# A column norm's second pass moved from VectorE to ScalarE and GpSimd, with a longer turn of slots, in a four-lane pipeline

## The chip, the cores and the metric

The kernel runs on one core of a Trainium2 chip. The metric is the device time of one execution in microseconds. The kernel before took 944.07 us (median of 3 runs, 943.11 to 945.72). Engines are called by the names of the profile: PE (TensorE, PEld its weight load), DVE (VectorE), ACT (ScalarE), POOL (GpSimd), SP (SyncE).

## What is computed

Four layers run one after another over 16 sequences of 256 tokens by 256 features (S = D = 256). The change touches the first two and the norm that opens the third:

```python
# layer 0, for each sequence; scale and shift come from a small conditioning net
out = silu(scale * layer_norm(x, gamma, beta) + shift)    # mean and variance over (S, D) together
out = out @ W_in + b_in
out = silu(scale * layer_norm(out, gamma, beta) + shift)
x = out @ W_out + b_out + x
# layer 1, routed: each sequence takes one of three small networks (c = 0, 1, 2)
out = {0: gelu(x @ w1_nr + b1) @ w2_nr + b2, 1: the same with the tsr weights,
       2: gelu(gelu(x @ w1_sr + b1) @ w2_sr + b2) @ w3_sr + b3}[c]
x = layer_norm_per_token(x + out) * gamma1 + beta1
# layer 2 begins with
x = layer_norm_per_token(x) * (1 + ada_scale) + ada_shift
# then attention with 16 heads, feed forward, and layer 3, a rotation of pairs
```

## The kernel before

The program has four stages with a barrier between them: `conditioning` (small nets, weights in), `first_layers` (layers 0 and 1 and the norm above), `attention` and `feed_forward`. The change lies in `first_layers` alone.

`first_layers` keeps all 16 sequences in flight through four lanes. A lane has its own tiles (`x`, `v`, `y`, `f`, `x1`, `x2`, `z`, `st` for column statistics) and two banks of PSUM. The work on one sequence is cut into 41 stages (`X_IN` to `NEXT_ADA`), and a table `SLOT` gives each stage a slot. `run_stages` walks the slots; in each slot it goes over the lanes 0 to 3 and, in a lane, over the stages that fall there. Lane l runs a quarter of a turn behind lane l-1, and a lane starts its next sequence one turn (`TURN_SLOTS`) after its last. All five engines walk the same table, and each issues only the stages that are its own. **A slot is an order and has no length**: what it sets is which instruction stands ahead of which in an engine's queue, and every queue is worked strictly in order. Dependences between engines are semaphores.

A quarter turn (11 slots before) is called a period here: one sequence enters and one leaves in it. p is the number of the sequence that enters, [p-1] a stage's work on the sequence before it. In one period DVE issues, in this order before the change:

- `X_IN`[p] (L666, statistics of x), `SUM_STATS`[p-4] (L643), `X_AGGR`[p] (L671), `X_SQUARE`[p] (L676, a column operation), `SUM_AGGR`[p-4] (L650)
- `X1`[p-2] (L707, waits for the product with W_out), `NORM0`[p] (L681, mean from PE)
- `Y_STATS`[p-1] (L666, waits for ACT's `Y`), `Y_AGGR`, `NORM0_VAR`[p] (L686, a column operation), `Y_SQUARE`[p-1] (L676)
- `NORM0_U`[p]: the column v+eps (L692, it releases POOL's reciprocal root) and (x - mean) * gamma over 128x512 (L695, x in PSUM); `SUM_VAR`[p-4] (L655, and L637 twice)
- `NORM1`[p-1] (L681), `NORM1_VAR`[p-1] (L686), `NORM0_V`[p] (L701: times the root, plus beta), `X2`[p-4] (L741 twice, waits for POOL's `RSTD2`)
- `NORM1_U`[p-1] (L692, L695 with y in SBUF), `STATS3`[p-4], `NORM1_V`[p-1] (L701), `AGGR3`, `VAR3`[p-4] (L655, L637 twice on `z`), `SUM`[p-3] (L715)

ACT issues in a period: `GELU`[p-3] (L585), `Y`[p-1] (L599, product with W_in out of PSUM), `GELU2`[p-3], `X1_COPY`[p-2] (L604), `SILU0`[p] (L578), `NEXT_ADA` (a DMA, L624), `SILU1`[p-1] (L578). Silu and Gelu need different tables, so there are two table loads a period.

POOL issues: `RSTD3`[p-5] (L759), `X_IN`[p] (L770, `xb` = x + b_out), `X3`[p-5] (L791 twice: z times the root; L794: plus a row), `X1_T`[p-2] (L780, `xs` = x1 + a bias row), `NORM0_U`[p] (L759, the root), `RSTD2`[p-4] (L759), `NORM1_U`[p-1] (L759).

PE issues the transposes (L507), the column means (L540, `X_MEAN` and `Y_MEAN`), `Y_MM`, `HIDDEN_MM` and `HIDDEN2_MM` (L515), `OUT0` and `OUT1` (L524). Loads of the next x go out on SP and wait for `xT`, `in0` and `xb` of the lane's last sequence.

Of the kernel before, what the change touches and what calls it, by code (L numbers as in the profile page):

```python
# [19 lines left out]
ALU = mybir.AluOpType  # L20
# [7 lines left out]
TC = S // P  # L28
# [7 lines left out]
HD = D // NH  # L36
LANES = 2
LANES_A = 4
TURN_SLOTS = 44


SLOT = (0, 1, 1, 2, 2, 3, 5, 7, 7, 10, 14, 14, 14, 15, 17, 18, 18, 19, 20, 20, 22, 24, 26, 28, 30, 33, 36,
        37, 40, 43, 44, 45, 49, 51, 51, 52, 53, 54, 55, 56, 63)
EPS = 1e-5
TWO_PI = 2.0 * np.pi

# [353 lines left out]
def flat(tile):  # L400
    return tile[:, :, :].rearrange("p c s -> p (c s)")


def first_layers(nc, a, t, ps, ada):
# [37 lines left out]
    with ExitStack() as ctx:  # L442
# [130 lines left out]
        @block.scalar  # L573
        def _(act):
            def silu(l, i, done):

                for c in range(DC):
                    last = act.activation(f[l][:, c, :], v[l][:, c, :], ACT.Silu,  # L578
                                          scale=t["scale0"][:, c, bass.ds(LANES_A * i + l, 1)],
                                          bias=t["shift0"][:, c, bass.ds(LANES_A * i + l, 1)])  # L580
                last.then_inc(s[done], 1)

            def gelus(l, bias, chunks, done):
                for m in range(chunks):
                    last = act.activation(f[l][:, m, :], bank(l, (MA, MB)[m // 2])[:, (m % 2) * S:(m % 2 + 1) * S],  # L585
                                          ACT.Gelu, bias=vecs[:, VEC[bias] + m:VEC[bias] + m + 1])
                last.then_inc(done, 1)

            def stage(st_, i, l):
                n = LANES_A * i + (l + 1)  # L590

                if st_ in (SILU0, SILU1):
                    j = 0 if st_ == SILU0 else 1
                    wait_apart(act, s[f"v{j}"], n)
                    silu(l, i, f"s{j}")
                elif st_ == Y:
                    act.wait_ge(s["y_mm"], n)
                    for c in range(DC):
                        last = act.activation(y[l][:, c, :], bank(l, MA)[:, c * S:(c + 1) * S], ACT.Identity,  # L599
                                              bias=vecs[:, VEC["L0_b_in"] + c:VEC["L0_b_in"] + c + 1])  # L600
                    last.then_inc(s["y"], 1)
                elif st_ == X1_COPY:
                    act.wait_ge(s["x1T"], n)
                    act.activation(f[l][:, 0:DC, :].rearrange("p c s -> p (c s)"), bank(l, XT),  # L604
                                   ACT.Copy).then_inc(s["x1_copy"], 1)
                elif st_ == GELU:
                    def hidden(way):
                        act.wait_ge(s["g_mm"], n)
                        gelus(l, HIDDEN[way][1], HIDDEN[way][2], s["g"])
                    by_route(act, act.value_load(t["cond"][0:1, bass.ds(LANES_A * i + l, 1)]), hidden)  # L610
                elif st_ == GELU2:
                    def hidden2(way):
                        act.wait_ge(r["g2_mm"][l], i + 1)
                        if way == 2:
                            gelus(l, "sr_b2", DC, r["g2"][l])
                        else:
                            act.sem_inc(r["g2"][l], 1)
                    by_route(act, act.value_load(t["cond"][0:1, bass.ds(LANES_A * i + l, 1)]), hidden2)

                elif st_ == NEXT_ADA:  # L620

                    if not isinstance(i, int) or i + 1 < TURNS:
                        wait_apart(act, s["x3"], n)
                        act.dma_start(flat(adab[l]), ada[LANES_A * i + (l + LANES_A)].partition_broadcast(P)).then_inc(ada_in[l], 16)  # L624

            run_stages(act, stage)

        @block.vector
        def _(dve):
            def after(l, i, j):  # L630

                wait_apart(dve, own[l], OWN * i + j)
# [24 lines left out]
            def stage(st_, i, l):  # L657
# [9 lines left out]
                elif st_ in (X_AGGR, Y_AGGR):  # L667

                    j = 0 if st_ == X_AGGR else 1
                    after(l, i, 5 * j + 1)  # L670
                    dve.bn_aggr(st[l][:, j, 0:2], bn[l][:, 0, :]).then_inc(own[l], 1)  # L671
                elif st_ in (X_SQUARE, Y_SQUARE):

                    j = 0 if st_ == X_SQUARE else 1
                    after(l, i, 5 * j + 2)
                    dve.scalar_tensor_tensor(st[l][:, j, 1:2], st[l][:, j, 0:1], st[l][:, j, 0:1],  # L676
                                             st[l][:, j, 1:2], ALU.mult, ALU.add).then_inc(s[f"in{j}"], 1)
                elif st_ in (NORM0, NORM1):
                    j = 0 if st_ == NORM0 else 1
                    dve.wait_ge(s[f"stat_mm{j}"], n)  # L680
# [76 lines left out]
        def _(pool):  # L757
# [6 lines left out]
            def stage(st_, i, l):  # L764
                n = LANES_A * i + (l + 1)

                if st_ == X_IN:

                    pool.wait_ge(x_in[l], 16 * i + 16)
                    pool.tensor_tensor(xb[l][:, :, :], x[l][:, :, :], row("b_out"), ALU.add).then_inc(s["xb"], 1)  # L770
                elif st_ in (NORM0_U, NORM1_U):
                    j = 0 if st_ == NORM0_U else 1
                    pool.wait_ge(s[f"ve{j}"], n)
                    rsqrt(l, st[l][:, j, 6:7], st[l][:, j, 5:6], 1, f"rstd{j}")
                elif st_ == X1_T:
                    route = pool.value_load(t["cond"][0:1, bass.ds(LANES_A * i + l, 1)])

                    def add_bias(way):
                        pool.wait_ge(s["x1"], n)
                        pool.tensor_tensor(xs[l][:, :, :], x1[l][:, :, :], row(OUTER[way][1]), ALU.add).then_inc(s["xb2"], 1)  # L780
                    by_route(pool, route, add_bias)
                elif st_ in (RSTD2, RSTD3):
                    j = 0 if st_ == RSTD2 else 1
                    pool.wait_ge(s[f"ve{j + 2}"], n)
                    rsqrt(l, rs[l][:, j, :], rv[l][:, j, :], TC, f"rstd{j + 2}")
                elif st_ == X3:

# [827 lines left out]
```

## Time and profile before

| | before |
|---|---|
| median of 3 runs | 944.07 us |
| profiled execution | 943.05 us, of which 941.3 us span |
| `first_layers` | about 35.8 to 265.9 us of the span |
| `attention`, `feed_forward` | from 267 us to the end |
| mean granted TensorE clock | 0.94 |

Times in the rows are microseconds from the start of the span. A line of the timeline has the start, the duration, the engine, the line of the code, the operation with its tiles, and in brackets the idle time of that engine just before it with what ended it. Instructions on DVE and ACT overlap a little at their ends (the next starts some 0.1 us before the last one's end is recorded), so a sum is made of starts and not of durations. A row of groups gives the count, the busy time in all, the mean of one in ns, and the idle time before with what ended it.

### The profile page before, as it was taken

The page shows a single profiled execution, that of the slowest core. Times are in us where ns is not written, and L with a number is a line of the kernel's source. Part 1 is how long each engine was busy: PE and PEld are TensorE (multiplying, and loading weights), DVE is VectorE, ACT ScalarE, POOL GpSimd, SP SyncE. Part 2 cuts the span into 40 slices and gives each one's busy share as a digit, 9 for nine tenths or more (in the row PEclk, how much of TensorE's full clock was granted, in tenths as well). Part 3 has the DMA queues.
Part 4 walks back from the last instruction along what each step waited for, and adds up shares of the span by engine and source line. Part 5 has one row for each costly group of instructions (what it writes and reads, how often), then busy time and mean ns, then how long its engine had stood idle before and what let it go on. Part 6 is the DMA issues. An engine that isn't in the chain of part 4 may idle for free. (4 is left out here: it accounts for less than half of the span.)

```text
span 941.3 us, 20923 instructions
## 1 busy us (share of the span) xinstructions
PE 793.2 (84%) x5813; PEld 667.0 (71%) x5814; DVE 642.8 (68%) x2184; ACT 600.6 (64%) x1282; POOL 593.4 (63%) x464
## 2 busy tenths in 40 slices
PE   3669878879737787998989889988988799999996
PEld 2658667667535566777667677766765699999996
DVE  4367998998726476888768778777876545555542
ACT  2036555556316586898868788887877556666662
POOL 1134665666576586878877787887872256666653
PEclk9589989899968899999989999999999799999999
DMA  8610111000049988999998999999980000000000
GB/s 280 192 34 21 39 46 42 25 24 24 13 156 268 270 229 254 273 275 273 286 263 249 260 278 267 273 272 278 267 251 2 1 23 22 23 22 22 22 17 28
DMA packets 125761, 137.99 MB, mean 147 GB/s; under 512 B 12748, under 2 KB 115060, under 8 KB 125588
## 3 DMA queue, kind: packets, MB, share of 16 engines
q1 hardware_dynamic: 123668, 133.26, 48.7%
q10 hardware_dynamic: 1728, 3.15, 1.0%
q0 software_dynamic: 320, 1.05, 0.3%
q8 instruction: 21, 0.34, 0.2%
q14 instruction: 24, 0.20, 0.1%
HBM read 112.48 MB, written 21.00 MB: 142 GB/s over the span
## 5 line engine op out<-in xcount | busy, mean ns | idle before, releaser
L1332 POOL TENSOR_TENSOR b_bias<-b_bias,b_mask_sum 128x1024 f32<-128x1024 f32 x128 | 302.0, 2381 | 92.5 <-DMA b_bias<-in_fside_Bx16xSxS 89.5
L1182 ACT ACTIVATE b_prob<-b_prob,b_lowest 128x256 f32<-128x256 f32 x512 | 223.1, 504 | 8.6 <-DVE b_lowest L1268 8.6
L1268 DVE CUSTOM_DVE_ANT_0 b_prob<-ps,b_bias 128x256 f32<-128x256 f32 x512 | 190.6, 420 | 11.9 <-PE ps L1087 6.1
L1100 PE MATMUL ps<-ident,b_prob 128*128 128x128 f32 x1024 | 162.6, 282 | 15.1 <-ACT b_prob L1182 9.5
L1100 PEld LDWEIGHTS ps<-ident,b_prob 128*128 128x128 f32 x1024 | 128.7, 145 | 46.7 <-issue 14.6
L1087 PE MATMUL ps<-b_k_stack,b_q_stack 96*128 96x512 f32 x256 | 122.7, 482 | 39.9 <-DMA b_q_stack<-q_rows 33.3
L1189 ACT ACTIVATE b_pT<-ps 128x512 f32<-128x512 f32 x160 | 95.4, 596 | 67.3 <-PE ps L1100 64.7
L1276 DVE COPY b_pT<-ps 128x512 f32<-128x512 f32 x96 | 66.0, 687 | 36.3 <-PE ps L1100 36.0
L1087 PEld LDWEIGHTS ps<-b_k_stack,b_q_stack 96*128 96x128 f32 x256 | 50.5, 198 | 45.4 <-issue 33.9
L379 PE MATMUL ps<-c_h_part,w_ff 128*128 128x256 f32 x256 | 74.2, 290 | 0.8 <-DVE c_h_part L1491 0.8
L381 PE MATMUL ps<-c_h_part,w_ff 128*128 128x256 f32 x256 | 73.4, 287 | 0.0
L380 PE MATMUL ps<-c_h_part,w_ff 128*128 128x256 f32 x256 | 73.4, 287 | 0.0
L379 PE MATMUL ps<-w_ff,c_act_part 128*128 128x256 f32 x256 | 73.0, 285 | 0.0
L381 PE MATMUL ps<-w_ff,c_act_part 128*128 128x256 f32 x256 | 72.5, 283 | 0.0
L380 PE MATMUL ps<-w_ff,c_act_part 128*128 128x256 f32 x256 | 72.4, 283 | 0.0
L1114 PE MATMUL ps<-b_pT,b_v 128*32 128x256 f32 x1024 | 70.0, 392 | 0.6 <-DVE b_ctx L1288 0.6
L1501 DVE TENSOR_TENSOR c_act_part<-c_act,c_act_part 128x512 fp32r<-128x512 f32 x64 | 47.3, 740 | 30.7 <-ACT c_act_part L1462 29.8
L578 ACT ACTIVATE a_f<-a_v,shift,scale 128x256 f32<-128x256 f32 x64 | 35.1, 595 | 38.5 <-DVE a_v L701 38.4
L1445 ACT ACTIVATE c_h<-ps,vecs 128x256 f32<-128x256 f32 x32 | 16.4, 561 | 67.2 <-PE ps L1414 67.2
L1531 POOL TENSOR_TENSOR x<-x,rows 128x512 f32 (+1 forms) x16 | 23.6, 1477 | 52.5 <-DVE c_norm L1484 52.5
L1458 ACT ACTIVATE c_act<-ps,vecs 128x256 f32<-128x256 f32 x128 | 53.0, 465 | 1.6 <-PE ps L381 1.5
L759 POOL TENSOR_TENSOR a_st<-a_st,halves 128x1 f32<-128x1 f32 x32 | 24.6, 768 | 44.6 <-DVE a_st L692 44.6
(201 smaller groups left out, 2066.7 us busy)
## 6 DMA issues: line engine op xcount, KB each, us to landing
b_bias<-in_fside_Bx16xSxS SPq DMA_DIRECT2D x64, 1024.0 KB, 7.8
b_k_stack<-k_rows SPq DMA_DIRECT2D x192, 64.0 KB, 3.1
b_q_stack<-q_rows SPq DMA_DIRECT2D x96, 128.0 KB, 5.9
k_rows<-b_k SPq DMA_DIRECT2D x16, 512.0 KB, 6.0
q_rows<-b_q SPq DMA_DIRECT2D x16, 512.0 KB, 3.5
x_lane<-in_x SPq DMA_DIRECT2D x16, 256.0 KB, 2.7
out<-c_rot SPq DMA_DIRECT2D x16, 256.0 KB, 2.1
b_x_rows<-x SPq DMA_DIRECT2D x15, 256.0 KB, 6.7
```

Of the source, the lines that this page charges most:

```text
L379: pe.matmul(out, lhs[0], rhs[0], start=first, stop=False)
L380: pe.matmul(out, lhs[0], rhs[1], start=False, stop=False)
L381: return pe.matmul(out, lhs[1], rhs[0], start=False, stop=last)
L1087: pe.matmul(ps[:, S_BANK + x % 4, :], q_stack[:, pair, c * P:(c + 1) * P], k_stack[:, pair, :, :].rearrange("p j s -> p (j s)"), start=Tru ...
L1100: last = pe.transpose(ps[:, T_BANK + x % 2, j * P:(j + 1) * P], prob[:, x % NP_, j * P:(j + 1) * P], t["ident"][:, :])
L1114: last = pe.matmul(ps[VW * h:VW * (h + 1), V_BANK, 0:S], v_ones[l][:, kc, g * GH + h, :], pT[:, x // GU % 2, h, kc, :], start=(kc == 0), s ...
L1182: act.activation(prob[:, r, j * S:(j + 1) * S], prob[:, r, j * S:(j + 1) * S], ACT.Exp, bias=lowest[:, r, j:j + 1], scale=-1.0).then_inc(e ...
L1189: act.activation(pT[:, x // GU % 2, 2 * p:2 * p + 2, :, c * P:(c + 1) * P], ps[:, T_BANK + x % 2, :].rearrange("p (j c q) -> p j c q", j=2 ...
L1268: dve.tensor_tensor_reduce(prob[:, r, j * S:(j + 1) * S], ps[:, S_BANK + x % 4, j * S:(j + 1) * S], bias[:, g, 2 * p + j, c, :], -1.0, 3.0 ...
L1276: dve.tensor_copy(pT[:, x // GU % 2, 2 * p:2 * p + 2, :, c * P:(c + 1) * P], ps[:, T_BANK + x % 2, :].rearrange("p (j c q) -> p j c q", j= ...
L1332: pool.tensor_tensor(bias[:, g, :, c, :], bias[:, g, :, c, :], mask_sum[l][:, c:c + 1, :].to_broadcast([P, GH, S]), ALU.add).then_inc(bias ...
L1458: last = act.activation(act_[l][:, m, :], bank(l, j)[:, (m % 2) * S:(m % 2 + 1) * S], ACT.Gelu_apprx_sigmoid, bias=vecs[:, VEC["ff_b1"] + ...
```

## The change

The second pass of both (S,D) norms leaves DVE. `NORM0_V` and `NORM1_V` become two instructions: ACT multiplies v by the root (a 128x512 Identity with a column as scale), then POOL adds beta (a 128x512 tensor_tensor). Four column operations a sequence change their form on DVE. The scaling in `X3` goes from POOL to ACT; POOL keeps the addition. The turn has 48 slots, a period 12, and the table is shifted.

```diff
-TURN_SLOTS = 44
+TURN_SLOTS = 48
-SLOT = (0, 1, 1, 2, 2, 3, 5, 7, 7, 10, 14, 14, 14, 15, 17, 18, 18, 19, 20, 20, 22, 24, 26, 28, 30, 33, 36,
-        37, 40, 43, 44, 45, 49, 51, 51, 52, 53, 54, 55, 56, 63)
+SLOT = (0, 1, 1, 2, 2, 3, 5, 7, 9, 12, 16, 16, 16, 17, 19, 20, 20, 21, 22, 24, 26, 28, 30, 32, 34, 37, 40,
+        41, 44, 47, 48, 49, 53, 55, 55, 56, 57, 58, 59, 60, 67)
...
             def stage(st_, i, l):      # ScalarE
...
+                if st_ in (NORM0_V, NORM1_V):
+                    j = 0 if st_ == NORM0_V else 1
+                    act.wait_ge(s[f"u{j}"], n)
+                    wait_apart(act, s[f"rstd{j}"], n)
+                    act.activation(flat(v[l]), flat(v[l]), ACT.Identity, scale=st[l][:, j, 6:7]).then_inc(s[f"scaled{j}"], 1)
...
+                elif st_ == X3:
+                    act.wait_ge(s["t2"], n)
+                    wait_apart(act, s["rstd3"], n)
+                    for q in range(TC):
+                        last = act.activation(z[l][:, q, :], z[l][:, q, :], ACT.Identity, scale=rs[l][:, 1, q:q + 1])
+                    last.then_inc(s["t2s"], 1)
...
-                    dve.scalar_tensor_tensor(st[l][:, j, 1:2], st[l][:, j, 0:1], st[l][:, j, 0:1],
-                                             st[l][:, j, 1:2], ALU.mult, ALU.add).then_inc(s[f"in{j}"], 1)
+                    dve.tensor_scalar(st[l][:, j, 1:2], st[l][:, j, 0:1], st[l][:, j, 0:1],
+                                      st[l][:, j, 1:2], ALU.mult, ALU.add).then_inc(s[f"in{j}"], 1)
...
-                elif st_ in (NORM0_V, NORM1_V):
-                    j = 0 if st_ == NORM0_V else 1
-                    after(l, i, 5 * j + 5)
-                    dve.wait_ge(s[f"rstd{j}"], n)
-                    dve.scalar_tensor_tensor(flat(v[l]), flat(v[l]), st[l][:, j, 6:7], flat(t["betaT"]),
-                                             ALU.mult, ALU.add).then_inc(s[f"v{j}"], 1)
...
             def stage(st_, i, l):      # GpSimd
...
+                elif st_ in (NORM0_V, NORM1_V):
+                    j = 0 if st_ == NORM0_V else 1
+                    pool.wait_ge(s[f"scaled{j}"], n)
+                    pool.tensor_tensor(flat(v[l]), flat(v[l]), flat(t["betaT"]), ALU.add).then_inc(s[f"v{j}"], 1)
...
                 elif st_ == X3:
-                    pool.wait_ge(s["t2"], n)
-                    wait_apart(pool, s["rstd3"], n)
-                    for q in range(TC):
-                        last = pool.tensor_scalar(z[l][:, q, :], z[l][:, q, :], rs[l][:, 1, q:q + 1], 0.0, ALU.mult, ALU.add)
-                    last.then_inc(s["t2s"], 1)
-                    pool.wait_ge(s["t2s"], n)
+                    wait_apart(pool, s["t2s"], n)
```

`NORM0_VAR` and `NORM1_VAR` go from scalar_tensor_tensor to tensor_scalar in the same way. Taken modulo 12, the new table gives these orders in a period, p not a multiple of 4 (where it is, stages of one slot change places):

- DVE: `X_IN`[p], `SUM_STATS`[p-4], `X_AGGR`[p], `X_SQUARE`[p], `SUM_AGGR`[p-4], `NORM0`[p], `NORM0_VAR`[p], `X1`[p-2], `Y_STATS`[p-1], `Y_AGGR`[p-1], `Y_SQUARE`[p-1], `NORM0_U`[p], `SUM_VAR`[p-4], `X2`[p-4], `NORM1`[p-1], `NORM1_VAR`[p-1], `STATS3`[p-4], `NORM1_U`[p-1], `AGGR3`[p-4], `VAR3`[p-4], `SUM`[p-3]
- ACT: `SILU1`[p-2], `X3`[p-5], `GELU`[p-3], `Y`[p-1], `GELU2`[p-3], `NEXT_ADA`[p-5], `NORM0_V`[p], `X1_COPY`[p-2], `SILU0`[p], `NORM1_V`[p-1]
- POOL: `X3`[p-5], `X_IN`[p], `NORM0_U`[p], `X1_T`[p-2], `NORM0_V`[p], `RSTD2`[p-4], `NORM1_U`[p-1], `NORM1_V`[p-1], `RSTD3`[p-4]
- PE: `Y_MM`[p-1], `X_IN`[p], `OUT0`[p-2] and `X_MEAN`[p], `HIDDEN2_MM`[p-3], `X1_T`[p-2], `Y_MEAN`[p-1], `OUT1`[p-3], `HIDDEN_MM`[p-2]

## Rows read from the trace of the kernel before

**Rows 1.** Busy time by stretch: start:end, length, each engine's busy us (count), clock, DMA.

```profile
39.00:76.00 37.00, 25.24 (x104) 20.32 (x105) 24.34 (x55) 14.86 (x27) 12.33 (x13) 0.81 0.15 42
76.00:124.00 48.00, 40.35 (x195) 33.79 (x193) 42.15 (x129) 27.88 (x46) 28.14 (x32) 0.96 0.12 38
```

**Rows 2.** Timeline of DVE through one period, 94.80 to 106.75 us.

```profile
94.80 0.15 DVE L692 TENSOR_SCALAR a_st<-a_st 128x1 f32<-128x1 f32 x1
...
96.83 0.75 DVE L701 SCALAR_TENSOR_TENSOR a_v<-a_v,a_st,betaT 128x512 f32<-128x512 f32 x1
97.50 0.88 DVE L741 SCALAR_TENSOR_TENSOR a_x<-a_x,a_rs,rows 128x256 f32<-128x256 f32 x2
98.29 0.15 DVE L692 TENSOR_SCALAR a_st<-a_st 128x1 f32<-128x1 f32 x1
...
99.01 0.75 DVE L643 BATCH_NORM_STATS2 a_bt<-a_x 128x6 f32<-128x256 f32 x2
99.67 0.74 DVE L701 SCALAR_TENSOR_TENSOR a_v<-a_v,a_st,betaT 128x512 f32<-128x512 f32 x1
...
104.67 0.68 DVE L666 BATCH_NORM_STATS2 a_bn<-a_y 128x6 f32<-128x512 f32 x1
...
105.56 1.08 DVE L686 SCALAR_TENSOR_TENSOR a_st<-a_st 128x1 f32<-128x1 f32 x1
106.56 0.21 DVE L676 SCALAR_TENSOR_TENSOR a_st<-a_st 128x1 f32<-128x1 f32 x1
106.75 0.15 DVE L692 TENSOR_SCALAR a_st<-a_st 128x1 f32<-128x1 f32 x1
```

**Rows 3.** Timeline of ACT in the same period.

```profile
100.60 1.09 ACT L578 ACTIVATE a_f<-a_v,shift,scale 128x256 f32<-128x256 f32 x2 [0.48 <-DVE a_v L701]
101.72 1.28 ACT L585 ACT_TABLE_LOAD   x1
103.01 0.84 ACT L585 ACTIVATE a_f<-ps,vecs 128x256 f32<-128x256 f32 x2
103.74 0.84 ACT L599 ACTIVATE a_y<-ps,vecs 128x256 f32<-128x256 f32 x2
105.56 0.60 ACT L604 ACTIVATE a_f<-ps 128x512 f32<-128x512 f32 x1 [0.98 <-PE ps L507]
```

**Rows 4.** Timeline of POOL in the same period.

```profile
95.04 0.55 POOL L759 TENSOR_TENSOR a_st<-a_st,halves 128x1 f32<-128x1 f32 x1 [0.35 <-DVE a_st L692]
95.77 0.88 POOL L759 TENSOR_TENSOR a_rs<-a_rv,halves 128x2 f32<-128x2 f32 x1 [0.19 <-DVE a_rv L655]
98.52 0.98 POOL L759 TENSOR_TENSOR a_st<-a_st,halves 128x1 f32<-128x1 f32 x1 [1.87 <-DVE a_st L692]
105.36 1.26 POOL L780 TENSOR_TENSOR a_xs<-a_x,rows 128x512 f32<-128x512 f32 x1
```

**Rows 5.** The column v+eps (L692): first and last of the twelve sequences 4 to 15.

```profile
82.64 0.15 DVE L692 TENSOR_SCALAR a_st<-a_st 128x1 f32<-128x1 f32 x1 [0.23 <-issue]
...
220.49 0.15 DVE L692 TENSOR_SCALAR a_st<-a_st 128x1 f32<-128x1 f32 x1
```

**Rows 6.** Two DVE instructions beside a POOL addition, near the end, all engines.

```profile
242.78 1.89 DVE L637 SCALAR_TENSOR_TENSOR a_x<-a_x,a_mv,rows 128x256 f32<-128x256 f32 x2
...
242.88 1.51 POOL L780 TENSOR_TENSOR a_xs<-a_x,rows 128x512 f32<-128x512 f32 x1 [1.84 <-DVE a_x L707]
```

**Rows 7.** Timeline of PE while the pipeline fills: the same product twice.

```profile
51.29 3.78 PE L515 MATMUL ps<-a_f,w_W_in 128*128 128x256 f32 x8 [2.60 <-ACT a_f L578]
...
62.72 1.99 PE L515 MATMUL ps<-a_f,w_W_in 128*128 128x256 f32 x8
```

**Rows 8.** Groups of first_layers by line and shape (40 to 290 us): the operations moved.

```profile
L701 DVE SCALAR_TENSOR_TENSOR a_v<-a_v,a_st,betaT 128x512 f32<-128x512 f32 x32 | 29.5, 922 | 2.6 <-POOL a_st L759 2.5
...
L791 POOL TENSOR_SCALAR a_z<-a_z,a_rs 128x256 f32<-128x256 f32 x32 | 15.0, 480 | 1.3 <-POOL a_rs L759 1.1
```

**Rows 9.** Timeline of POOL at the end of first_layers: the last scaling of z.

```profile
263.66 0.94 POOL L791 TENSOR_SCALAR a_z<-a_z,a_rs 128x256 f32<-128x256 f32 x2 [0.16 <-POOL a_rs L759]
```

More of the change, by code:

```diff
@@ L472, in first_layers @@
             "s0", "y", "s1", "x1_copy", "g",
-            "in0", "ve0", "v0", "in1", "ve1", "v1", "x1",
+            "in0", "ve0", "u0", "scaled0", "v0", "in1", "ve1", "u1", "scaled1", "v1", "x1",
             "ve2", "t1", "ve3", "t2",
             "xb", "rstd0", "rstd1", "xb2", "rstd2", "x2", "rstd3", "t2s", "x3")}
-        own, OWN = [sem(f"a_vector_own{l}") for l in range(LANES_A)], 10
+        own, OWN = [sem(f"a_vector_own{l}") for l in range(LANES_A)], 8
         own_t, OWN_T = [sem(f"a_vector_own_t{l}") for l in range(LANES_A)], 4
@@ L590, in stage @@
                 n = LANES_A * i + (l + 1)
-                if st_ in (SILU0, SILU1):
+                if st_ in (NORM0_V, NORM1_V):
[3 more added lines that the diff above has]
+                    act.activation(flat(v[l]), flat(v[l]), ACT.Identity, scale=st[l][:, j, 6:7]).then_inc(s[f"scaled{j}"], 1)
+                elif st_ in (SILU0, SILU1):
                     j = 0 if st_ == SILU0 else 1
@@ L669, in stage @@
                     j = 0 if st_ == X_AGGR else 1
-                    after(l, i, 5 * j + 1)
+                    after(l, i, 4 * j + 1)
                     dve.bn_aggr(st[l][:, j, 0:2], bn[l][:, 0, :]).then_inc(own[l], 1)
@@ L674, in stage @@
                     j = 0 if st_ == X_SQUARE else 1
-                    after(l, i, 5 * j + 2)
-                    dve.scalar_tensor_tensor(st[l][:, j, 1:2], st[l][:, j, 0:1], st[l][:, j, 0:1],
-                                             st[l][:, j, 1:2], ALU.mult, ALU.add).then_inc(s[f"in{j}"], 1)
+                    after(l, i, 4 * j + 2)
+                    dve.tensor_scalar(st[l][:, j, 1:2], st[l][:, j, 0:1], st[l][:, j, 0:1],
+                                      st[l][:, j, 1:2], ALU.mult, ALU.add).then_inc(s[f"in{j}"], 1)
                 elif st_ in (NORM0, NORM1):
@@ L684, in stage @@
                     j = 0 if st_ == NORM0_VAR else 1
-                    after(l, i, 5 * j + 3)
-                    dve.scalar_tensor_tensor(st[l][:, j, 4:5], st[l][:, j, 2:3], st[l][:, j, 2:3], st[l][:, j, 3:4],
-                                             ALU.mult, ALU.subtract).then_inc(own[l], 1)
+                    after(l, i, 4 * j + 3)
+                    dve.tensor_scalar(st[l][:, j, 4:5], st[l][:, j, 2:3], st[l][:, j, 2:3], st[l][:, j, 3:4],
+                                      ALU.mult, ALU.subtract).then_inc(own[l], 1)
                 elif st_ in (NORM0_U, NORM1_U):
                     j = 0 if st_ == NORM0_U else 1
-                    after(l, i, 5 * j + 4)
+                    after(l, i, 4 * j + 4)
                     dve.tensor_scalar(st[l][:, j, 5:6], st[l][:, j, 4:5], -1.0, EPS, ALU.mult, ALU.add).then_inc(s[f"ve{j}"], 1)
@@ L695, in stage @@
                     dve.scalar_tensor_tensor(flat(v[l]), flat(y[l]) if j else bank(l, XT), st[l][:, j, 2:3],
-                                             flat(t["gammaT"]), ALU.subtract, ALU.mult).then_inc(own[l], 1)
-                elif st_ in (NORM0_V, NORM1_V):
-                    j = 0 if st_ == NORM0_V else 1
-                    after(l, i, 5 * j + 5)
-                    dve.wait_ge(s[f"rstd{j}"], n)
-                    dve.scalar_tensor_tensor(flat(v[l]), flat(v[l]), st[l][:, j, 6:7], flat(t["betaT"]),
-                                             ALU.mult, ALU.add).then_inc(s[f"v{j}"], 1)
+                                             flat(t["gammaT"]), ALU.subtract, ALU.mult).then_inc(s[f"u{j}"], 1)
                 elif st_ == X1:
```

## The prediction

> **What bounds the kernel now.** I read the busy times by stretch first, to find the engine of `first_layers`. Over 76 to 124 us DVE is busy 42.15 of 48 us, PE 40.35, POOL 28.14, ACT 27.88 [rows 1]. DVE looks like the bound. I then followed DVE's timeline through one period, from one entering sequence's column v+eps (L692, called ve0 below) to the next one's: 94.80 to 106.75, 11.95 us [rows 2]. DVE has almost no gap there. But the same 11.95 us are also a loop of waits through other engines, and this loop is what the change touches. In it four points matter: ve0 at 94.80; `X2` at 97.50, 2.70 later; the second norm's column (L692 again, ve1) at 98.29, 0.79 later; `Y_STATS` at 104.67, 6.38 later; next ve0 at 106.75, 2.08 later [rows 2]. The piece of 6.38 runs through ACT: v is ready when L701 (99.67, 0.74) ends, `SILU1` runs from 100.60, the Gelu table loads from 101.72, `GELU` from 103.01, `Y` from 103.74 to 104.58, and DVE's `Y_STATS` begins at 104.67 [rows 3]. So DVE's work and the loop are balanced: shortening DVE alone gains nothing where the loop does not shorten. The mean over the eleven periods from sequence 4 to 15 is (220.49 - 82.64) / 11 = 12.53 us [rows 5]; some are longer than 11.95 because of the third route's longer products and of DVE waiting for POOL.
>
> **DVE's side: what is removed.** Two L701 a sequence, 0.67 and 0.66 us from start to start in this period (97.50 - 96.83, and the like for the second), 922 ns in the mean with waits [rows 2, 8]. The four column operations become tensor_scalar: the short scalar_tensor_tensor takes 0.21, the tensor_scalar L692 0.15 [rows 2], so 4 x 0.06. The one that took 1.08 us [rows 2] stood beside POOL's addition `xs`, 105.36 to 106.62 [rows 4]: it ended when POOL did. I count 0.86 of it as gone, since in the new order `xs` starts only after ve0. DVE's work per period is then 11.95 - 1.33 - 0.24 - 0.86 = 9.5 us. That would be the gain if DVE alone set the period.
>
> **The loop, hop by hop, in the new order.** (1) *ve0 to `X2`.* Before, DVE's own work filled these 2.70 us. Now POOL's queue between them holds the root, `xs`, the new addition of beta, and then `RSTD2`, for which `X2` waits, and DVE has only L695 and `SUM_VAR` to do meanwhile. POOL starts the root 0.24 after L692 (95.04) and needs 0.55 [rows 4]; `xs` takes 1.26 [rows 4]; the addition of beta is the same shape and operation, 1.26; `RSTD2` takes 0.88 [rows 4]; some 0.1 for the release. With starts overlapping, 0.24 + 0.52 + 1.25 + 1.25 + 0.86 + 0.08 = 4.2. ACT's product for the beta addition is hidden under `xs`: it can start near 1.0, when L695 has ended, and is done by 1.9, when `xs` ends at 2.0. `SUM_VAR`'s two halves (L637) meet `xs` on the way. Near the end of the stage the trace shows such a meeting: a pair took 1.89 instead of 0.88 beside `xs`, and `xs` 1.51 instead of 1.26 [rows 6, 4, 2]; the two take turns, one instruction each. If DVE gets one half in between `xs` and beta, POOL is 0.4 later; both, 0.85. So 4.2 to 5.1; I take 4.6, one half, as in that row.
>
> (2) *`X2` to ve1.* The pair 0.79 [rows 2], `NORM1` and `NORM1_VAR` some 0.4 with the wait for the first's result, `STATS3` 0.66 (L643, 99.01 to 99.67 [rows 2]): 1.85, bounds 1.8 to 2.0. Before, it was 0.79, as the others stood elsewhere in the order.
>
> (3) *ve1 to `Y_STATS`.* Root done at 98.52 + 0.98, 1.2 after ve1 [rows 2, 4]; then, instead of L701, ACT's product over 128x512 and POOL's addition. No row has an Identity of 128x512 out of SBUF: the copy of that size out of PSUM takes 0.60 and the pair of Silus over the same elements 1.09 [rows 3]; I take 0.7, nearer the row that is one instruction of that shape. With two hand-overs of 0.15 (L701 to `SILU1` shows 0.19), 0.72 + 0.15 + 0.15 + 1.25 replace 0.74 and 0.15 or so: +1.35. Then `SILU1` 1.09 as before. New behind it on ACT, ahead of `GELU`, is `X3`'s pair: two Identities of 128x256, each 0.4 to 0.6 (`Y`'s pair, the same shape out of PSUM, 0.84; the Silus 1.09) [rows 3]: +0.85. Its own waits (z and the root of the last norm) end before `SILU1` does, as `RSTD3` follows the addition of beta on POOL at once. The rest is as before. 6.38 + 1.35 + 0.85 = 8.6; bounds 8.3 to 9.0. Queued behind the new waits are `GELU` and `Y` on ACT, for which PE's `HIDDEN2_MM` and DVE's `Y_STATS` wait.
>
> (4) *`Y_STATS` to ve0.* 2.08 less the 0.86 held by POOL: 1.2; bounds 1.1 to 1.7, since a column operation as tensor_scalar may still be held where POOL adds.
>
> Sum: 4.6 + 1.85 + 8.6 + 1.2 = 16.3 us against 11.95; bounds 15.4 to 17.8. DVE's 9.5 us lie inside it, idle the rest.
>
> **Edits that cost nothing here.** The scaling leaves POOL, 0.94 a pair [rows 9]; POOL's 28.14 in 48 us [rows 1], 7.0 a period, become 7.0 - 0.94 + 2.52 = 8.6 of work in 16.3. ACT's 27.88 in 48 [rows 1], 6.9 a period, become 9.2. No table load is added as long as Identity, which `Y` runs today between Gelu and Silu, needs none. `NEXT_ADA`'s DMA stands right before `NORM0_V` on ACT now; its wait (x3) ends while `Y` runs, and it is one issue as before. SP's loads of x wait for `xb`, which stands behind `X3` on POOL now, with three periods to spare. If one of these covers were gone, it would add its own 0.3 to 1 us to the loop.
>
> **Ends of the stage.** While the pipeline fills (sequences 0 to 4) there is no `X2`, but the second root waits behind the first norm's addition on POOL, and ACT's second product behind `SILU0`: I work out +0.4, +1.7, +2.5, +1.4, together +6 us for the four periods. In the drain the last loop piece adds some 4, the last sequence's product and addition 1.3, `X3` standing ahead of `SILU1`[15] and of `GELU`[15] 1.7 and 0.8: +8. At the very end ACT's pair replaces POOL's 0.94 [rows 9], no difference.
>
> **Sum.** 11 x (16.3 - 12.53) = 41.5, + 6 + 8 = 55.5 us. The profiled execution took 943.05 us (span 941.3); it becomes 998.5. The median shown is 1.0 above it: 999.5, and I say **999 us**. With the bounds 15.4 and 17.8, and 5 to 18 for the ends, it is 980 to 1020.
>
> **Rivals.** *DVE is the bound and its relief counts.* By the trace, DVE's busy share is the highest [rows 1]. Then periods fall towards the next engine's work, PE's 40.35 in 48, that is by up to 16% of 12.5 or 2 us: 12 x 2 = 24 us, 920 us. It needs ve0 to `X2` to stay near 2.7, so POOL's four instructions to stand off DVE's path; the strict order of the queues speaks against it, and so does the loop's exact 11.95. Chance 0.06. The Trainium skill (Perfetto Trace Analysis, Identifying the Most-Contended Engine) would have the engine with the highest occupancy optimised first; by that rule this rival wins, and here I give the loop more weight.
>
> *The port eats the gain.* POOL's additions hold DVE's operations with two inputs in SBUF, as in [rows 2, 4, 6]. If the loop were loose, DVE's 9.5 us plus two further additions of 1.26 that DVE waits out make 12.0: no change, 944. Chance 0.03. The same skill (SBUF — State Buffer, Who interferes with whom) says that the later of the two is blocked for the whole of the earlier; by it, each addition costs DVE its 1.26 at most.
>
> *A slot keeps its length.* If POOL's line between ve0 and `X2` is hidden for a reason I miss, only hop 3 grows, by 1.35, and the period is 13.2, near 12/11 of the old: some 17 to 25 us in all, 965 us. Chance 0.1.
>
> *PE falls to its lower clock.* In the fill PE waited 2.6 us and then took 3.78 us for a product that took 1.99 later; the granted clock of that stretch is 0.81 of 2.4 GHz, against 0.96 in the full pipeline [rows 7, 1], and 3.78 against 1.99 is about what the lower level of 1.2 GHz gives. With PE's 40.35 in 48, 10 us a period, spread over 16.3 the gaps grow. If `OUT0` takes 3.8 us, `X1` ends after `Y` does, and the loop grows by some 1.5: + 16, 1015 us. Chance 0.2.
>
> **How the numbers follow.** The forecast (980 to 1010) has 0.61. The range 975 to 1025 holds it and the clock rival and leaves out the other three, with 0.19. Faster by over 0.3% (about what a measurement of this kernel can tell from no change) has 0.06, within it 0.03, slower 0.91.
>
> **What would show it.** Right: ve0 to ve0 near 16 us with DVE idle before `X2` until POOL's L759, DVE's next long idle before `Y_STATS` until ACT's `Y`; ACT never waiting between `SILU1` and `Y`; `attention` and `feed_forward` unchanged. Wrong: `X2` starting within 3 us of ve0 (the first and third rivals), DVE without gaps (the port), or `X1` later than `Y` with products of 3.8 us (the clock).

## The result, and the profile after

The changed kernel takes **1014.99 us** (median of 4 runs, 1011.45 to 1019.29) against 943.59 (4 runs, 942.27 to 945.72): ratio 1.0769, 95% interval 1.0737 to 1.0800. On another chip it took 1008.87 beside 940.77, ratio 1.0733 (1.0702 to 1.0764). The change makes the kernel slower by 7 to 8%.

First the busy times, in the columns of [rows 1] with PEld behind PE, over the eleven periods from ve0 of sequence 4 to ve0 of sequence 15. The kernel before:

```profile
82.70:220.50 137.80, 114.13 (x518) 94.11 (x516) 126.51 (x375) 79.09 (x128) 87.33 (x99) 0.93 0.11 34
```

and the changed kernel:

```profile
93.80:286.20 192.40, 139.17 (x521) 109.55 (x519) 124.30 (x355) 101.86 (x171) 103.53 (x99) 0.80 0.09 26
```

The same work of eleven sequences takes 192.4 us instead of 137.8. DVE (third) executes 20 instructions less and is busy 124.30 us against 126.51: what was taken off it came back in another form, seen below. ACT and POOL are busy 23 and 16 us more, and yet no engine is near full: DVE idles 68 of 192 us, where it idled 11 of 138. The time went into waiting. The timeline of all engines in one period of the changed kernel shows where (it answers to [rows 2 to 4]; DVE's column v+eps, ve0 and ve1, is now L703, `X2` is L746, `Y_STATS` the L677 that reads a_y):

```profile
112.11 0.14 DVE L703 TENSOR_SCALAR a_st<-a_st 128x1 f32<-128x1 f32 x1
...
112.33 0.55 POOL L764 TENSOR_TENSOR a_st<-a_st,halves 128x1 f32<-128x1 f32 x1 [3.08 <-DVE a_st L703]
...
112.85 1.27 POOL L789 TENSOR_TENSOR a_xs<-a_x,rows 128x512 f32<-128x512 f32 x1
112.90 2.91 DVE L648 SCALAR_TENSOR_TENSOR a_x<-a_x,a_mv,rows 128x256 f32<-128x256 f32 x2
113.03 0.72 ACT L596 ACTIVATE a_v<-a_v,a_st 128x512 f32<-128x512 f32 x1 [2.64 <-DVE a_v L706]
...
114.08 1.45 POOL L783 TENSOR_TENSOR a_v<-a_v,betaT 128x512 f32<-128x512 f32 x1
115.49 0.88 POOL L764 TENSOR_TENSOR a_rs<-a_rv,halves 128x2 f32<-128x2 f32 x1
...
116.47 0.88 DVE L746 SCALAR_TENSOR_TENSOR a_x<-a_x,a_rs,rows 128x256 f32<-128x256 f32 x2 [0.67 <-POOL a_rs L764]
...
118.38 0.14 DVE L703 TENSOR_SCALAR a_st<-a_st 128x1 f32<-128x1 f32 x1
...
118.59 0.97 POOL L764 TENSOR_TENSOR a_st<-a_st,halves 128x1 f32<-128x1 f32 x1 [2.22 <-DVE a_st L703]
...
119.66 0.72 ACT L596 ACTIVATE a_v<-a_v,a_st 128x512 f32<-128x512 f32 x1 [1.59 <-POOL a_st L764]
...
120.46 1.26 POOL L783 TENSOR_TENSOR a_v<-a_v,betaT 128x512 f32<-128x512 f32 x1 [0.90 <-ACT a_v L596]
...
121.83 1.09 ACT L578 ACTIVATE a_f<-a_v,shift,scale 128x256 f32<-128x256 f32 x2 [1.45 <-POOL a_v L783]
...
122.83 0.89 ACT L629 ACTIVATE a_z<-a_z,a_rs 128x256 f32<-128x256 f32 x2
122.98 3.58 PE L524 MATMUL ps<-w_W_out,a_f 128*128 128x256 f32 x8 [2.42 <-ACT a_f L578]
...
125.76 0.84 ACT L604 ACTIVATE a_y<-ps,vecs 128x256 f32<-128x256 f32 x2
...
126.81 0.16 DVE L692 COPY a_st<-ps 128x2 f32<-128x2 f32 x1 [3.95 <-PE ps L540]
...
127.27 0.68 DVE L712 TENSOR_TENSOR a_x<-ps,a_xb 128x512 f32<-128x512 f32 x1
127.87 0.68 DVE L677 BATCH_NORM_STATS2 a_bn<-a_y 128x6 f32<-128x512 f32 x1
...
129.31 0.14 DVE L703 TENSOR_SCALAR a_st<-a_st 128x1 f32<-128x1 f32 x1
```

Read it by starts. `X2` begins 4.36 us after ve0, when POOL's line of root, `xs`, beta and `RSTD2` is over; meanwhile DVE's pair L648 lasts 2.91 us beside two additions (1.89 beside one in [rows 6]; `X2`'s pair of the same shape takes 0.88). The second half of the pair has this line of its own; the first runs from 112.90 to 114.40:

```profile
114.32 1.48 DVE L648 SCALAR_TENSOR_TENSOR a_x<-a_x,a_mv,rows 128x256 f32<-128x256 f32 x1
```

So each half ends 0.28 us after an addition does, the first after `xs` (114.12), the second after beta (115.53). The group of L648 in the eleven periods (count, busy us, mean ns of one):

```profile
L648 DVE SCALAR_TENSOR_TENSOR a_x<-a_x,a_mv,rows 128x256 f32<-128x256 f32 x22 | 25.9, 1215 | 0.0
```

The same group was 9.6 us before (L637), and the moved L701 18.1: 16.3 of the 18.1 came back as busy time without work. From ve1 on the second norm's v goes root, ACT 0.72, POOL 1.26, and reaches `SILU1` at 121.83, 3.45 after ve1 (before: 100.60 - 98.29 = 2.31 [rows 2, 3]); then `X3`'s pair (L629) stands ahead of the Gelu, and `Y` ends at 126.60. DVE waits 3.95 us. In this period `OUT0` (L524, w_W_out) took 3.58 us. PE had waited 2.42 just before, and the granted clock from 122.9 to 126.6 us was 0.54 of 2.4 GHz, near the lower level of 1.2 GHz (1.00 in the 2.5 us before; 0.84 from 88 to 150 us). So `X1` (L712) ends after `Y`, and hop 3 is 9.49 instead of the 8.25 of periods in which `OUT0` takes 1.99.

The hops from the timelines, in us (start to start; "usual" is a period in which PE's products run at their short length and none of the events below falls):

| | before [rows 2] | forecast | after, usual |
|---|---|---|---|
| (1) ve0 to `X2` | 2.70 | 4.6 (4.2 to 5.1) | 4.35 to 4.6 |
| (2) `X2` to ve1 | 0.79 | 1.85 (1.8 to 2.0) | 1.91 |
| (3) ve1 to `Y_STATS` | 6.38 | 8.6 (8.3 to 9.0) | 8.25 |
| (4) `Y_STATS` to ve0 | 2.08 | 1.2 (1.1 to 1.7) | 1.27 to 1.45 |
| period | 11.95 | 16.3 (15.4 to 17.8) | 15.9 to 16.0 |
| mean of the eleven periods [rows 5] | 12.53 | 16.3 | 17.49 |

Only periods 11 and 13 of this profile are usual in all four hops; experiment 7 below has seven such periods, of 15.8 to 16.0 us. The last line of the table comes from ve0 of sequence 4 and of sequence 15 on the changed kernel, (286.17 - 93.76) / 11 = 17.49:

```profile
93.76 0.15 DVE L703 TENSOR_SCALAR a_st<-a_st 128x1 f32<-128x1 f32 x1
...
286.17 0.14 DVE L703 TENSOR_SCALAR a_st<-a_st 128x1 f32<-128x1 f32 x1
```

The profiled execution (1017.07 us, span 1015.3) is 74.0 us longer than that of before. The pieces: first ve0 3.0 later (conditioning ended later in this execution; in the repeated run it is at the old place), fill 8.1 longer (52.3 against 44.2), the eleven periods 54.6, drain 10.4 (55.8 against 45.4), `attention` and `feed_forward` 2.1 less. The prediction had 6, 41.5 and 8.

### The profile page after: what moved, and what is told of

It reads as the page before. It is cut to its first block and busy times, and to the rows that moved or that the text cites. A ratio compares the mean times of both kernels' runs of the same rounds, so it can differ in the third digit from the quotient of the medians.

```text
span 1015.3 us, 20981 instructions
## 1 busy us (share of the span) xinstructions
PE 836.1 (82%) x5813; PEld 695.3 (68%) x5814; DVE 633.0 (62%) x2152; ACT 634.1 (62%) x1346; POOL 616.6 (61%) x464
## 5 line engine op out<-in xcount | busy, mean ns | idle before, releaser
L596 ACT ACTIVATE a_v<-a_v,a_st 128x512 f32<-128x512 f32 x32 | 23.1, 721 | 85.2 <-DVE a_v L706 60.4
L524 PE MATMUL ps<-w_W_out,a_f 128*128 128x256 f32 x128 | 41.9, 485 | 21.3 <-ACT a_f L578 21.3
L1449 ACT ACTIVATE c_h<-ps,vecs 128x256 f32<-128x256 f32 x32 | 16.3, 559 | 67.5 <-PE ps L1418 67.5
L783 POOL TENSOR_TENSOR a_v<-a_v,betaT 128x512 f32<-128x512 f32 x32 | 43.5, 1360 | 22.0 <-ACT a_v L596 22.0
```

## The experiments

Ratios are against the kernel before on the same chip; its medians there were 942.36 (experiments 1 to 4), 940.77 (5, 7, 8 and the repeat), 941.07 (9, 10) and 940.79 (11, 12) us.

**1 and 2. The table alone, and the edits alone.** The first is the kernel before with the new `TURN_SLOTS` and `SLOT`; the second is the changed kernel with the old ones.

```diff
-TURN_SLOTS = 44
+TURN_SLOTS = 48        # experiment 1; experiment 2 is the change with this taken back
...                      (and SLOT)
```

> The kernel before with the new table of slots and turn alone; the second pass stays on VectorE, the scaling of z on GpSimd. If the loop of waits sets the period: ve0 to X2 grows from 2.7 to some 3.5 us (GpSimd's xs stands ahead of RSTD2 now), X2 to ve1 from 0.8 to 1.95 (STATS3 and the two NORM1 stages stand between them now), ve1 to Y_STATS stays 6.4, Y_STATS to ve0 falls from 2.1 to 1.4, as xs no longer stands beside the column operations: period 13.2 against 12.5, 950 to 960 us. Rival, the table is only room for the longer hops and costs nothing by itself: 942 to 946. Rival, a longer turn costs its length, 12/11 of every period: 958 to 965 with ve0 to X2 unchanged at 2.7.

> All of the change but the table: the turn of 44 slots and the old SLOT stay. If the loop sets the period: ve0 to X2 stays near 4.1 (the beta addition still stands ahead of RSTD2), X2 to ve1 is 0.8 again, but ScalarE's second product stands behind SILU0 and ve1 comes earlier against it, so ve1 to Y_STATS is 8.5 to 9.5: period 15 to 15.5 against 17.5, 980 to 995 us. Rival, the new table gives the longer hops the room they need: without it the time is at or above the changed kernel's 1015.

Measured: the table alone 966.60 us, ratio 1.0233 (1.0163 to 1.0302); the edits alone 985.67, ratio 1.0453 (1.0383 to 1.0524). Together 2.3 + 4.5 = 6.8%, near the whole 7.3 to 7.7. The table, which removes no work and adds none, costs a third. It was expected to cost less, since hop 3 was taken to stay at 6.4; it is 7.2 to 7.3 in the usual periods. DVE's timeline in experiment 1 shows why:

```profile
110.18 0.70 DVE L676 SCALAR_TENSOR_TENSOR a_st<-a_st 128x1 f32<-128x1 f32 x1
110.81 0.23 DVE L650 BATCH_NORM_AGGREGATE a_mv<-a_bt 128x2 f32<-128x6 f32 x2
111.36 0.16 DVE L681 COPY a_st<-ps 128x2 f32<-128x2 f32 x1 [0.32 <-PE ps L540]
111.62 0.48 DVE L686 SCALAR_TENSOR_TENSOR a_st<-a_st 128x1 f32<-128x1 f32 x1
112.03 0.68 DVE L707 TENSOR_TENSOR a_x<-ps,a_xb 128x512 f32<-128x512 f32 x1
112.63 0.68 DVE L666 BATCH_NORM_STATS2 a_bn<-a_y 128x6 f32<-128x512 f32 x1
```

`X1` (L707) stands behind `NORM0` and `NORM0_VAR` in the new order. They wait for a mean that PE forms behind `OUT0`, and both scalar_tensor_tensor columns (0.70, 0.48) are held while POOL adds, as in [rows 2]. `Y` had ended at 111.37; `Y_STATS` begins at 112.63. With the edits, `Y` itself ends 8.2 after ve1 and hides this. In experiment 2 the hops of a usual period are 3.76, 0.80, 8.51 and 1.28: the edits alone cost 1 us in hop 1 and 2 in hop 3.

**3, 4 and 8. Undoing single steps of the new order.** 3 puts `X3`'s scaling back on POOL; 4 moves `RSTD2` from slot 55 to 53, ahead of `xs` and beta in POOL's queue; 8 does both.

```diff
-                elif st_ == X3:                # ScalarE; the pair goes back to GpSimd (3, 8)
...
-        ..., 53, 55, 55, 56, 57, ...
+        ..., 53, 53, 55, 56, 57, ...           # RSTD2 (4, 8)
```

> The change without its last part: the scaling of z stays on GpSimd. In the changed kernel's trace Y_STATS is behind X1, and X1 behind OUT0 at 3.6 us, and not behind ScalarE's Y, in most periods. If so, taking X3's 0.85 us from between SILU1 and GELU gains only in the one period of four where X3 stands ahead of SILU1: 3 x 0.9 us and a little in the drain, 1008 to 1013 us. Rival, Y is what ends last and X3 on ScalarE costs its 0.85 in each period: some 10 to 13 us, 1002 to 1005.

> The change with one slot moved: RSTD2 at 53 in place of 55, so that GpSimd computes it before xs and before the beta addition. X2 then starts some 2.0 us after ve0 and not 4.3. If the loop is as I read it, most of this is given back at once: ve1 comes at 4 us after ve0, but ScalarE's second product stands behind SILU0, which ends near 6.9; SILU1 then starts 0.5 us earlier than now and the period falls by 0.5: 1005 to 1012 us. Rival, X2's wait is the cost itself: the period falls by the whole 2 us or so, 990 to 995.

> The changed kernel with X3's scaling back on POOL and RSTD2 one stage earlier. Loop theory: each shortens another hop, so they add: ve0 to X2 1.9, X2 to ve1 3.9, ve1 to Y_STATS 7.4, Y_STATS to ve0 1.35, period 14.5, 985 to 989 us. Rival: POOL's queue with the scaling in it becomes the loop, or the two gains are the same gain (PE's clock staying up): 995 to 999.

Measured: 997.96, ratio 1.0586 (1.0507 to 1.0665); 998.52, 1.0580 (1.0513 to 1.0647); both 988.70, 1.0504 (1.0469 to 1.0539). `X3` on ACT costs 0.45 to 0.8 in hop 3 (usual 7.45 to 7.8 instead of 8.25), so the scaling's relief of POOL is paid for by ACT: 1.5 to 1.8% of the whole, more than either number expected for it; 4 came out between its two. In 4 hop 1 shrinks from 4.36 to 1.92, yet hop 2 grows from 1.91 to 3.85. The timeline of experiment 4:

```profile
125.49 0.86 POOL L764 TENSOR_TENSOR a_rs<-a_rv,halves 128x2 f32<-128x2 f32 x1 [0.18 <-DVE a_rv L666]
126.33 1.26 POOL L789 TENSOR_TENSOR a_xs<-a_x,rows 128x512 f32<-128x512 f32 x1
126.46 2.81 DVE L746 SCALAR_TENSOR_TENSOR a_x<-a_x,a_rs,rows 128x256 f32<-128x256 f32 x2 [0.27 <-POOL a_rs L764]
127.55 1.44 POOL L783 TENSOR_TENSOR a_v<-a_v,betaT 128x512 f32<-128x512 f32 x1
```

`X2`'s pair took 2.81 instead of 0.88: it met the two additions that it no longer waited for in the queue. What POOL's order had cost, holding now costs. In sum hops 1 and 2 fall by 0.5 to 0.7 us in most periods, and by 1.1 to 2.9 in periods 4, 8 and 9: together 10.5 of the 12.8 us by which the eleven periods (176.4 us) are shorter than in the repeat of the changed kernel (189.2). The rest is hop 3, as `OUT0` took 1.99 in every usual period. In the eleven periods the two steps add up, as the loop has it: against the repeat 3 saves 8.0 us, 4 saves 12.8 and 8 saves 21.5 (8's hops 1.93, 3.84, 7.5 to 7.8, 1.27 to 1.45).

**7, and the changed kernel once more. PE's clock.** Experiment 7 makes PE form the product with W_in twice, so that it idles less ahead of `OUT0`; the result is the same.

```diff
                     pe.wait_ge(s["s0"], n)
+                    for m in range(DC):
+                        for k in range(DC):
+                            pe.matmul(bank(l, MA)[:, m * S:(m + 1) * S], w["W_in"][:, k, m * P:(m + 1) * P], f[l][:, k, :],
+                                      start=(k == 0), stop=(k == DC - 1))
                     to_features(l, "W_in", DC, DC, s["y_mm"])
```

> The changed kernel with PE's product with W_in done twice (same result), so that PE idles less before OUT0. Clock theory: OUT0 takes 2.0 us instead of 3.6 in the roughly six of eleven periods that have 3.6, X1 ends before Y again, and hop 3 goes from 9.4 to 8.2 there: 7 to 10 us less, 1004 to 1009. Rival: the length of OUT0 has another cause (its operands, the column means beside it), so nothing changes or PE's additional 2 us delay something: 1013 to 1020.

> The changed kernel once more, beside the others on this chip: 1010 to 1020 us, with OUT0 at 3.6 us in about half of the eleven periods and the long period in which the second half of the turn starts over again. If that one long period is a property of the kernel, it is there again; if it is of that execution, it is gone and its time is 2 to 5 us less.

Measured: 1013.07 (ratio 1.0777, 1.0747 to 1.0806) and 1008.87. PE's timeline in experiment 7:

```profile
119.54 1.99 PE L546 MATMUL ps<-a_f,w_W_in 128*128 128x256 f32 x8
121.37 1.89 PE L515 MATMUL ps<-a_f,w_W_in 128*128 128x256 f32 x8
124.41 1.99 PE L524 MATMUL ps<-w_W_out,a_f 128*128 128x256 f32 x8 [0.71 <-ACT a_f L582]
```

The mechanism shows: PE waits 0.71 instead of 2.42, `OUT0` takes 1.99, the granted clock of the eleven periods is 0.91 instead of 0.83, and hop 3 is 8.25 in every usual period; the eleven periods are 3.3 us shorter than in the repeat (185.9 against 189.2). The time did not fall and lies where the rival had it, since in the fill, where nothing covers it, the second product costs more than that (fill 56.4 us against 49.5). So the lower level costs 3 us in the repeat and, by hop 3's excess over 8.25 in periods 5, 6, 7, 9, 10 and 14 (1.2 + 1.2 + 0.7 + 0.7 + 0.6 + 1.2), 5.6 in the first profile. The long period 8 came back in the repeat (21.93 us).

**5. The column operations alone**, on the kernel before:

```diff
-                    dve.scalar_tensor_tensor(st[l][:, j, 4:5], st[l][:, j, 2:3], st[l][:, j, 2:3], st[l][:, j, 3:4],
-                                             ALU.mult, ALU.subtract).then_inc(own[l], 1)
+                    dve.tensor_scalar(st[l][:, j, 4:5], st[l][:, j, 2:3], st[l][:, j, 2:3], st[l][:, j, 3:4],
+                                      ALU.mult, ALU.subtract).then_inc(own[l], 1)
```

(and L676 likewise)

> The kernel before with the four column operations of a sequence as tensor_scalar, everything else as it was. Loop theory: the hold of 0.86 us by POOL's addition in Y_STATS to ve0 goes in those of the eleven periods that have it (9 or so of 15), as a tensor_scalar of one column stood free in all runs so far; period 11.95 to 11.1 there, 934 to 940 us in all. Rival: DVE is packed, so the instruction behind it is held in its place, or the loop waits for POOL elsewhere: 942 to 945 us.

Measured: **935.01 us, ratio 0.9937 (0.9914 to 0.9959)**, faster than both kernels. Its timeline, beside [rows 2, 4]:

```profile
107.77 1.26 POOL L780 TENSOR_TENSOR a_xs<-a_x,rows 128x512 f32<-128x512 f32 x1
...
107.96 0.27 DVE L686 TENSOR_SCALAR a_st<-a_st 128x1 f32<-128x1 f32 x1
108.15 0.27 DVE L676 TENSOR_SCALAR a_st<-a_st 128x1 f32<-128x1 f32 x1
108.34 0.15 DVE L692 TENSOR_SCALAR a_st<-a_st 128x1 f32<-128x1 f32 x1
```

Beside POOL's addition the column that took 1.08 now takes 0.27, hop 4 goes to 1.27, and the usual period to 11.13. This part of the change is worth keeping; the rest lost more than ten times as much.

**9 and 10. Does DVE's load count?** The statistics of the entering x are taken three times instead of once (for which the tile `bn` grows), 1.2 us more of DVE's work a period: in 9 on the changed kernel, in 10 on experiment 5's.

```diff
                         dve.wait_ge(x_in[l], 16 * i + 16)
+                        for c in (1, 2):
+                            dve.bn_stats(bn[l][:, c, :], flat(x[l]))
```

> The changed kernel with the statistics of the entering x (a 128x512 bn_stats, 0.60 us from start to start) taken three times instead of once, so that DVE has 1.2 us more work a period, about what the change took off it. Loop theory: DVE waits over 3 us for the column mean behind that place, so the work goes into that wait and the period stays: 1007 to 1016 us. Rival (DVE's work sets the time): 12 to 16 periods of 1.2, 1023 to 1032.

> The kernel before with its column operations as tensor_scalar, and the same two statistics more. There DVE has no gap between the second norm and Y_STATS, and X1 ends when Y does. Loop and DVE are balanced, so each added microsecond of DVE is paid: hop 3 goes from 6.3 to 7.5, 11 to 15 periods of 1.2, 948 to 953 us. Rival: the loop alone sets the period and DVE has slack in it: 935 to 940.

Measured: 9 took 1055.32 (ratio 1.1194, 1.1153 to 1.1236), beyond both numbers; 10 took 947.18 (1.0053, 1.0024 to 1.0082). In 10 the mean period went from 11.96 to 12.95 us: there DVE has little slack, and 1.0 of each 1.2 us is paid. In 9 the mean period is 17.24 us against 17.20 in the repeat. That they are equal is luck: 9 lacks the repeat's long period 8 (18.15 us instead of 21.93). Against experiment 12 below, which lacks it too, the eleven periods of 9 are 3.2 us longer (189.65 against 186.46) for 13 us more of DVE's work: most of it went into waits, as the loop has it. `first_layers` ended at 339.2. The loss stood elsewhere: the rest of the span took 717.0 us instead of 672.9, in a stage whose code is the same. Busy times of one turn of attention's loop end, experiment 9:

```profile
560.00:580.00 20.00, 12.68 (x85) 8.67 (x78) 7.82 (x35) 8.50 (x20) 10.80 (x5) 0.77 0.84 224
```

and the page's DMA queue for instructions in the changed kernel and in experiment 9 (packets, MB, share):

```profile
q14 instruction: 29, 0.24, 0.1%
```

```profile
q14 instruction: 54, 0.44, 0.1%
```

PE is busy 12.7 us of 20 there, DVE, ACT and POOL 7.8 to 10.8 (in the 20 us behind it 19.0, and 14.1 to 16.0), once in some 60 us, and 25 more packets of instructions were loaded. Their times settle where. From 440 to 760 us, all of it in attention's loop, experiment 9 loaded 28:

```profile
q14 instruction: 28, 0.23, 0.3%
```

and the changed kernel, its repeat and experiments 11 and 12 none. One of DVE's waits in that loop, and the next:

```profile
509.00 0.42 DVE L1274 CUSTOM_DVE_ANT_0 b_prob<-ps,b_bias 128x256 f32<-128x256 f32 x1 [6.29 <-issue]
...
515.37 0.42 DVE L1274 CUSTOM_DVE_ANT_0 b_prob<-ps,b_bias 128x256 f32<-128x256 f32 x1 [2.92 <-issue]
```

There are two such waits in each turn of the loop, 2.9 to 7.0 us long, and in each of the ten from 440 to 700 us one or two of these packets were moved. The kernel before and experiments 1, 2, 5 and 10 have 24; the repeat of the changed kernel has 29.

**11 and 12. The place of DVE's instructions.** 64 writes of one column each are put ahead of `first_layers` on DVE, in 11 to experiment 9, in 12 to the changed kernel (`pad` is a new scratch tile).

```diff
+            for c in range(64):
+                dve.memset(pad[:, c:c + 1], 0.0)
```

> The changed kernel with the two further statistics on DVE and, ahead of first_layers, 64 writes of one column of a scratch tile on DVE (at most 4 us, mostly while DVE waits for x anyway). The question is the 44 us that attention lost when first_layers got 32 DVE instructions more: gaps of some 7 us once a turn of its loop, with 54 instruction packets instead of 29. If these come from where DVE's instructions lie in its stream (loop against loading of instructions), 64 more ahead of everything move them: the gaps vanish and the time is 1007 to 1018. Rival (the added work itself, or the tile that grew, costs attention its time): 1050 to 1062, packets and gaps as before.

> The changed kernel with the same 64 writes and nothing else. If the hole of 2.2 and 1.5 us in DVE where the second half of first_layers' loop begins (period 8, 22 us) comes from where its instructions lie, it changes: gone, 1003 to 1008 us, or gone there and gaps in a later loop instead, 1020 to 1060. Rival (the hole belongs to the order of the work): the same hole at period 8, 1008 to 1018.

Measured: 11 took 1014.55 (ratio 1.0779, 1.0749 to 1.0808), 41 us less than 9 with 64 instructions more; 12 took 1010.08 (1.0737, 1.0710 to 1.0765). Both load 25 packets, and the rest of the span in 11, whose `bn` is as large as that of 9, is back at 675.7. In 12 the hole in period 8 is gone as well. DVE at the same place, the changed kernel first:

```profile
167.38 0.88 DVE L746 SCALAR_TENSOR_TENSOR a_x<-a_x,a_rs,rows 128x256 f32<-128x256 f32 x2 [1.70 <-POOL a_rs L764]
170.67 0.75 DVE L654 BATCH_NORM_STATS2 a_bt<-a_x 128x6 f32<-128x256 f32 x2 [2.41 <-issue]
173.25 0.16 DVE L692 COPY a_st<-ps 128x2 f32<-128x2 f32 x1 [1.82 <-issue]
```

and experiment 12:

```profile
164.56 0.88 DVE L749 SCALAR_TENSOR_TENSOR a_x<-a_x,a_rs,rows 128x256 f32<-128x256 f32 x2 [1.71 <-POOL a_rs L767]
165.48 0.75 DVE L657 BATCH_NORM_STATS2 a_bt<-a_x 128x6 f32<-128x256 f32 x2
166.15 0.14 DVE L695 COPY a_st<-ps 128x2 f32<-128x2 f32 x1
```

Period 8 is 18.14 us there instead of 22.43 and 21.93. In the changed kernel one packet of instructions was moved in each of the two holes, five from 160 to 180 us; in 12 none was from 160 to 180 us. So the 4 us belonged to where DVE's instructions lie, not to the order of the work. 12's time missed the 1003 to 1008 said for it and is no lower than the repeat's: in the profiled execution, its longest at 1016.22, the rest of the span is 5 us longer (678.3 against 672.9), which nothing here explains. With 9's loss taken out, the question of 9 is answered by 11 against 12: 1.2 us of DVE's work in each of 16 periods, 19 us, cost 4.5 us by the medians (1014.55 - 1010.08; the intervals of the two ratios overlap), and 2.6 us in the eleven periods of the profiles, which differ most in periods 7 and 11 (17.7 us each in 11, 15.5 and 15.6 in 12). DVE's load is not what sets the changed kernel's time.

## Why the prediction held, and where its sum was off

The measured 1014.99 lies in the range of 975 to 1025, but 16 us above the 999 that was said, and outside the forecast of 980 to 1010.

- *The loop, not DVE, decides.* Shown. With DVE's two L701 gone the period grew by 4 us, DVE idles a third of the time, and 19 us more of its work cost some 4.5 (11 against 12). The rival of the busiest engine gave 920. That DVE itself would fall to 9.5 us a period failed: it is busy 124.30 / 11 = 11.3, of which 16.3 / 11 = 1.5 is held. This is what the port rival described; it cost little because DVE then waited for POOL anyway. The Trainium skill (Perfetto Trace Analysis, Identifying the Most-Contended Engine) would start from the highest occupancy: on the kernel before it names an engine that is nearly full indeed (10 paid 1.0 us a period for 1.2), but relief there is worth only what the loop gives, and here the loop became 4 us longer.
- *Hop 1, 4.6.* Measured 4.35 to 4.6; POOL's queue decides it. One half of L648 does end between the ends of the two additions, as was said, but at another price: beta grew only from 1.26 to 1.45, 0.2 and not 0.4. It was DVE that waited, its pair taking 2.91 across both. The Trainium skill (SBUF — State Buffer, Who interferes with whom) calls the pair of ports that DVE and GpSimd share an exclusive lock. The trace agrees: the first half, begun 0.05 behind `xs`, ends only after it, and experiment 4's pair took 2.81.
- *Hop 2, 1.85.* Measured 1.91; experiment 1 has 1.85 with no edit, so it is the table's.
- *Hop 3, 8.6.* Measured 8.25 when PE is quick, just under its bounds. The split was +1.35, and `SILU1` came 1.14 later; `X3`'s pair +0.85, and taking it back gave 0.45 to 0.8 (experiment 3). Both causes hold.
- *Hop 4, 1.2, with the hold of 0.86 gone.* Measured 1.27 to 1.45, and experiment 5 shows the hold's end by itself. The instruction did not become shorter, as the prediction had it (4 x 0.06): it takes 0.27 against 0.21, but it isn't held.
- *The step that was mis-sized is 11 x (16.3 - 12.53).* It set a usual period of the new order against a mean that contains long ones, so it let the old long periods vanish. Usual against usual, 11 x (15.9 - 11.95) = 43.5. On top stand the new long periods, 11 x (17.49 - 15.9) = 17.5, less the old, 11 x (12.53 - 11.95) = 6.4: 54.6 together, the measured value. Its own usual period, 16.3, was 0.4 too long, and that hid 4.4 us of the miss. Of the 17.5, PE's lower level is 5.6 and period 8 6.5 (22.43 - 15.9), some 4 of it the hole that 12 removed; the rest is periods 4, 9 and 12.
- *The clock rival* was right in its place and price for a period (`X1` behind `Y`, +1.2 where 1.5 was said), but about half of the periods have it: 5.6 us and not 16. That its 1015 equals the median is a coincidence of sums.
- *Ends*: +6 and +8 became 8.1 and 10.4 (fill 5.3 in the repeat).

What stays open: why period 9 is longer, and by what rule the place of instructions costs time. That no order of the stages would let the moved second pass pay is not shown either: the runs have it in five arrangements, of which the best two took 985.67 and 988.70 us (experiments 2 and 8).

## What to carry to other kernels

Where in-order queues hand one tile round, write down the loop of starts (who waits for whom, once round) before trusting busy shares: moving work off the busiest engine pays only if the loop becomes shorter, and hand-overs and instructions on two idle engines can cost more than the one instruction that they replace, while the port takes back the busy time. Try the parts of a bundle alone: here the smallest part gained 0.6% by itself and the whole lost 7 to 8. Compare a worked-out period with the same kind of period, and carry the long ones separately.

## What was not expected of the hardware

A 128x1 tensor_scalar with two columns as scalars takes 0.27 us against 0.21 for the scalar_tensor_tensor, yet beside POOL's 128x512 addition it stays 0.27 where the other took 1.08. And the place of an engine's instructions can be worth 4% of a kernel: with 32 statistics more on DVE a later, untouched stage lost 44 us, and 64 idle writes ahead of them brought 41 back, with the packets of instructions falling from 54 to 25. That place matters is shown by 9, 11 and 12, and that instructions were loaded in DVE's waits, where the other runs loaded none, by the times of the packets. Whose instructions they hold the trace does not tell, so that DVE waits for its own is argued. A comparison of two kernels with different numbers of instructions should look at that queue first.
